# Cross-attention rewritten: row groups of 64, a shared ring of three banks, values of two key tiles in one run

### What is the reference?

```python
h = _ln(x, ln2_g, ln2_b)
q = (h @ ca_wq + ca_bq).reshape(Bx, Lx, H, HD) * scale
k = (y @ ca_wk + ca_bk).reshape(Bx, Ly, H, HD)
v = (y @ ca_wv + ca_bv).reshape(Bx, Ly, H, HD)
q = _apply_rope(q, cos[:Lx], sin[:Lx])
k = _apply_rope(k, cos[:Ly], sin[:Ly])
a = _attn(q, k, v, causal=False).reshape(Bx, Lx, E)   # softmax(q k^T) v
x = x + (a @ ca_wo + ca_bo)
```

### Which lines change?

The cross-attention gets a function of its own, fully unrolled. Each head has 32 rows: one for the shift, 24 for the parts of the features, the rest zero. Four heads fill 128 rows. Scores are contracted over 64 rows (two heads), with the other head's rows of the queries set to zero by a parity mask: two copies of the queries instead of four. The maxima products alternate between the two row groups of 64, as do the two score products of a key tile. The negated maxima are written into the query source and the queries are transposed a second time (S), in place of the maxima's own transpose. All transposes, maxima products and output products (Q, S, K, M, O, A, P) go through one ring of three banks in a fixed order. Values of two key tiles are issued together at each odd key tile, behind the scores of the tile two ahead, and the transposes stand behind those values.

```diff
+def cross_attention(nc, xs, norm, w, b, q_hi, q_lo, kv_dram, wo, bo, consts, identf):
...
+    PAIRS = NI // 2
+    FIRST, LAST_PAIR = {}, {}
+    left = iter(range(PAIRS))
+    for kt in range(KT):
+        FIRST[kt] = next(left)
+        if kt in (3, 7, 11):
+            LAST_PAIR[kt] = next(left)
+    assert next(left, None) is None
+    KEYS_AT = {3: 0, 5: 1, 7: 2, 9: 3}
+    SHIFTED_KT, VALUES_KT, ATTENTION_KT, PROJECT_KT, QUERY_KT = 1, 1, 3, 5, 11
+    def closes(s):
+        return s >= 1 and (s - 1) % G1 == G1 - 1
+    RING = []
+    for s in range(-3, TASKS):
+        for kt in range(KT):
+            if 0 <= s + 2 < TASKS:
+                RING += [("M", s + 2, 2 * FIRST[kt]), ("M", s + 2, 2 * FIRST[kt] + 1)]
+            if kt == SHIFTED_KT and 0 <= s + 1 < TASKS:
+                RING.append(("S", s + 1))
+            if kt == VALUES_KT and s >= 1:
+                RING.append(("O", s - 1))
+            if kt in KEYS_AT and s + 3 < TASKS:
+                RING.append(("K", s + 3, KEYS_AT[kt]))
+            if kt == QUERY_KT and s + 3 < TASKS:
+                RING.append(("Q", s + 3))
+            if kt == ATTENTION_KT and closes(s):
+                RING.append(("A", s - 1))
+            if kt == PROJECT_KT and closes(s):
+                RING.append(("P", s - 1))
+            if kt in LAST_PAIR and 0 <= s + 2 < TASKS:
+                RING += [("M", s + 2, 2 * LAST_PAIR[kt]), ("M", s + 2, 2 * LAST_PAIR[kt] + 1)]
+    RING += [("O", TASKS - 1), ("A", TASKS - 1), ("P", TASKS - 1)]
+    AT_RING = {u: i for i, u in enumerate(RING)}
+    BY_DVE = ("M", "O", "P")
+    DVE_DONE = {u: sum(v[0] in BY_DVE for v in RING[:i + 1]) for i, u in enumerate(RING)}
+    ACT_DONE = {u: i + 1 - DVE_DONE[u] for i, u in enumerate(RING)}
+    NRING = 3
...
+        st = [ctx.enter_context(nc.psum_tensor(f"{name}_st{i}", [P, 1024], F32)) for i in range(2)]
+        ring = [ctx.enter_context(nc.psum_tensor(f"{name}_ring{i}", [P, 512], F32)) for i in range(NRING)]
+        pO = ctx.enter_context(nc.psum_tensor(f"{name}_pO", [P, 512], F32))
...
+        def product(m):
+            return m // (NCH * HG), m // HG % NCH, m % 2 * 2 + m // 2 % 2
+        def bank(use):
+            return ring[AT_RING[use] % NRING]
+        def filled(use):
+            return AT_RING[use] + 1
...
+            def take(use):
+                i = AT_RING[use]
+                if i >= NRING:
+                    before = RING[i - NRING]
+                    if before[0] in BY_DVE:
+                        pe.wait_ge(r_dve, DVE_DONE[before])
+                    else:
+                        pe.wait_ge(r_act, ACT_DONE[before])
+                return bank(use)
+            def turn_keys(t, i):
+                if not 0 <= t < TASKS:
+                    return
+                pe.wait_ge(keys_ready, t // 2 + 1)
+                to = take(("K", t, i))
+                for n, kt in enumerate(range(TG * i, min(TG * i + TG, KT))):
+                    wd = kw(kt)
+                    last = nc.tensor.transpose(to[:, n * P:n * P + wd],
+                                               ksrc[0:wd, t // 2 % 2, kt, t % 2 * HG:t % 2 * HG + HG, :].rearrange("p j r -> p (j r)"),
+                                               identf[0:wd, 0:wd])
+                last.then_inc(r_mm, 1)
+            def turn_queries(t, what):
+                if not 0 <= t < TASKS:
+                    return
+                if what == "Q":
+                    pe.wait_ge(q_split, t // G1 + 1)
+                else:
+                    pe.wait_ge(m_neg, t + 1)
+                to, g = take((what, t)), t % G1
+                for qt in range(QT):
+                    last = nc.tensor.transpose(to[:, qt * P:(qt + 1) * P],
+                                               qsrc[:, t // G1 % 2, qt, HG * g:HG * (g + 1), :].rearrange("p j r -> p (j r)"), identf[:])
+                last.then_inc(r_mm, 1)
+            def maxima_products(t, pair):
+                if not 0 <= t < TASKS:
+                    return
+                for m in (2 * pair, 2 * pair + 1):
+                    qt, c, j = product(m)
+                    rows = slice(64 * (j // 2), 64 * (j // 2) + 64)
+                    if m == 0:
+                        pe.wait_ge(r_act, ACT_DONE["Q", t])
+                    to = take(("M", t, m))
+                    nc.tensor.matmul(to[:, 0:CH], QM[rows, t % 2, j % 2, qt * P:(qt + 1) * P],
+                                     KX[rows, t % G1, CSTART[c]:CSTART[c] + CH], start=True, stop=True).then_inc(r_mm, 1)
+            def key_scores(t, kt):
+                if not 0 <= t < TASKS:
+                    return
+                i = unit(t, kt)
+                if kt == 0:
+                    pe.wait_ge(r_act, ACT_DONE["S", t])
+                if i >= 2:
+                    pe.wait_ge(ex, i - 1)
+                wd = kw(kt)
+                for hp in range(2):
+                    rows = slice(64 * hp, 64 * hp + 64)
+                    last = nc.tensor.matmul(st[i % 2][0:wd, hp * 512:(hp + 1) * 512], KX[rows, t % G1, kt * P:kt * P + wd],
+                                            QS[rows, t % 2].rearrange("p v q -> p (v q)"), start=True, stop=True)
+                last.then_inc(st_mm, 1)
+            def values(t, kt):
+                if t < 0:
+                    return
+                i = unit(t, kt)
+                pe.wait_ge(ex, i + 1)
+                if kt == 0:
+                    pe.wait_ge(v_ready, t // 2 + 1)
+                    if t:
+                        pe.wait_ge(o_ev, t)
+                wd = kw(kt)
+                for j in range(HG):
+                    last = nc.tensor.matmul(pO[32 * j:32 * j + 32, 0:LQ], V[0:wd, t // 2 % 2, kt, t % 2 * HG + j, :],
+                                            pT[0:wd, i % 4, j * LQ:(j + 1) * LQ], start=kt == 0, stop=kt == KT - 1)
+                last.then_inc(pv, 1)
+            def turn_values(t):
+                pe.wait_ge(o_ev, t + 1)
+                to = take(("O", t))
+                for qt in range(QT):
+                    last = nc.tensor.transpose(to[:, qt * P:(qt + 1) * P], OT[:, qt * P:(qt + 1) * P], identf[:])
+                last.then_inc(r_mm, 1)
...
+            for s in range(-3, TASKS):
+                if s == 0:
+                    key_scores(0, 0)
+                    key_scores(0, 1)
+                for kt in range(KT):
+                    maxima_products(s + 2, FIRST[kt])
+                    if s >= 0:
+                        if kt + 2 < KT:
+                            key_scores(s, kt + 2)
+                        else:
+                            key_scores(s + 1, kt + 2 - KT)
+                    if kt % 2:
+                        values(s, kt - 1)
+                    if kt % 2 or kt == KT - 1:
+                        values(s, kt)
+                    if kt == SHIFTED_KT:
+                        turn_queries(s + 1, "S")
+                    if kt == VALUES_KT and s >= 1:
+                        turn_values(s - 1)
+                    if kt in KEYS_AT:
+                        turn_keys(s + 3, KEYS_AT[kt])
+                    if kt == QUERY_KT:
+                        turn_queries(s + 3, "Q")
+                    if kt == ATTENTION_KT and closes(s):
+                        turn_output(s - 1)
+                    if kt == PROJECT_KT and closes(s):
+                        project_output(s - 1)
+                    if kt in LAST_PAIR:
+                        maxima_products(s + 2, LAST_PAIR[kt])
...
+            def probabilities(t, kt):
+                if t < 0:
+                    return
+                i = unit(t, kt)
+                act.wait_ge(st_mm, i + 1)
+                nc.scalar.activation(pT[0:kw(kt), i % 4, :], st[i % 2][0:kw(kt), :], ACT.Exp).then_inc(ex, 1)
+            def keys_copy(t, i):
+                if not 0 <= t < TASKS:
+                    return
+                act.wait_ge(r_mm, filled(("K", t, i)))
+                lo, hi = TG * i * P, min(TG * (i + 1) * P, LK)
+                nc.scalar.copy(KX[:, t % G1, lo:hi], bank(("K", t, i))[:, 0:hi - lo]).then_inc(r_act, 1)
+            def queries_copy(t):
+                if not 0 <= t < TASKS:
+                    return
+                act.wait_ge(r_mm, filled(("Q", t)))
+                for v in range(2):
+                    last = nc.scalar.activation(QM[:, t % 2, v, :], bank(("Q", t))[:, 0:LQ], ACT.Copy, scale=parity[:, v:v + 1])
+                last.then_inc(r_act, 1)
+            def shifted_copy(t):
+                if not 0 <= t < TASKS:
+                    return
+                act.wait_ge(r_mm, filled(("S", t)))
+                for v in range(2):
+                    last = nc.scalar.activation(QS[:, t % 2, v, :], bank(("S", t))[:, 0:LQ], ACT.Copy, scale=parity[:, v:v + 1])
+                last.then_inc(r_act, 1)
+            def values_copy(t):
+                act.wait_ge(pv, (t + 1) * KT)
+                if t:
+                    act.wait_ge(r_mm, filled(("O", t - 1)))
```

(220 more changed lines are left out.)

### What does the profiler show before the change?

How to read it: one execution, slowest core, us unless ns; L and a number is a source line. 1 busy time by engine, 2 the same in 40 slices (tenths; PEclk the granted TensorE clock), 3 DMA queues, 4 the chain that set the end, 5 groups by cost and what they waited for, 6 DMA issues and landing times. The chain is left out here.

```text
span 2971.3 us, 60230 instructions
## 1 busy us (share of the span) xinstructions
PE 2821.5 (95%) x20328; PEld 2090.1 (70%) x20328; DVE 2008.0 (68%) x4113; ACT 1687.3 (57%) x4020; POOL 329.2 (11%) x488
## 2 busy tenths in 40 slices
PE   7999999999999999999999994996999999999998
PEld 6888888888888887888888883664555555555554
DVE  5666665666665665666666667777887877788772
ACT  4555655565555555555555552664465656566565
POOL 1101002002002002002002004222111111011100
PEclk9999999999999999999999997998999999999999
DMA  2010000100100100100100000001000000000000
GB/s 73 10 33 6 28 15 5 39 4 5 39 4 5 39 4 7 39 4 6 39 4 8 27 0 15 1 0 34 24 24 2 23 24 1 24 24 23 2 1 23
DMA packets 34769, 51.03 MB, mean 17 GB/s; under 512 B 4200, under 2 KB 31216, under 8 KB 32624
## 3 DMA queue, kind: packets, MB, share of 16 engines
q1 hardware_dynamic: 34672, 49.61, 5.1%
HBM read 26.53 MB, written 14.68 MB: 14 GB/s over the span
## 5 line engine op out<-in xcount | busy, mean ns | idle before, releaser
L636 DVE TENSOR_REDUCE mx<-S 128x1 f32<-128x402 f32 x1024 | 572.5, 572 | 409.6 <-PE S L348 407.5
L532 ACT ACTIVATE prob<-S,negm 128x402 f32<-128x402 f32 (+1 forms) x1024 | 604.6, 594 | 249.2 <-DVE negm L639 247.8
L1375 DVE TENSOR_REDUCE ca_mxc<-ca_mb 128x1 f32<-128x402 f32 x960 | 539.4, 574 | 167.4 <-PE ca_mb L1161 137.7
L439 PE MATMUL tb<-identf,prob 128*128 128x128 f32 (+1 forms) x3328 | 503.4, 274 | 4.8 <-ACT prob L532 4.8
L439 PEld LDWEIGHTS tb<-identf,prob 128*128 128x128 f32 (+1 forms) x3328 | 407.7, 140 | 83.4 <-issue 24.2
L1335 ACT ACTIVATE ca_pT<-ca_st 128x1024 f32<-128x1024 f32 (+1 forms) x416 | 421.6, 1034 | 75.6 <-PE ca_st L1178 75.3
L346 PE MATMUL S<-cTh,qh 128*128 128x402 f32 x1024 | 427.9, 418 | 10.6 <-ACT prob L532 6.6
L540 ACT COPY pT<-tb 128x512 f32<-128x512 f32 (+1 forms) x512 | 215.5, 421 | 380.0 <-PE tb L439 380.0
L645 DVE COPY pT<-tb 128x512 f32<-128x512 f32 x512 | 349.1, 682 | 112.1 <-PE tb L439 112.1
L372 PE MATMUL pO<-pT,V 128*64 128x256 f32 (+1 forms) x3328 | 399.7, 385 | 0.0
L1161 PE MATMUL ca_mb<-ca_KX,ca_QX 128*128 128x402 f32 x960 | 377.5, 409 | 20.4 <-issue 17.8
(11 more groups left out here) (224 smaller groups left out, 3202.8 us busy)
## 6 DMA issues: line engine op xcount, KB each, us to landing
kv_scratch<-kv SPq DMA_DIRECT2D x8, 1664.0 KB, 6.7
ca_kvb<-kv_scratch SPq DMA_DIRECT2D x8, 1664.0 KB, 6.9
Mr<-M SPq DMA_DIRECT2D x64, 128.0 KB, 2.0
ctx_tok<-in_ctx SPq DMA_DIRECT2D x8, 768.0 KB
out<-xs SPq DMA_DIRECT2D x4, 256.0 KB, 2.3
wq_sb<-in_L_xattn_wq SPq DMA_DIRECT2D x1, 512.0 KB, 3.8
wk_sb<-in_L_xattn_wk SPq DMA_DIRECT2D x1, 512.0 KB, 4.6
wv_sb<-in_L_xattn_wv SPq DMA_DIRECT2D x1, 512.0 KB, 5.1
```

What stands on the lines that cost most here:

```text
L439: last = nc.tensor.transpose(tb[g % 2][0:w, i * P:(i + 1) * P], prob[:, k % 2, kt * P:kt * P + w], identf[:])
L532: nc.scalar.activation(prob[:, k % 2, c * CH:c * CH + CH - lo], S[:, c, lo:CH], ACT.Exp, bias=negm[:, k % 2:k % 2 + 1], accum_out=dens[:, ...
L636: nc.vector.reduce_max(mx4[:, k % 2, c:c + 1], S[:, c, 0:CH], AX.X).then_inc(mx_c, 1)
L1375: nc.vector.reduce_max(mxc[:, g % 2, qt, j, c:c + 1], bank[:, 0:CH], AX.X).then_inc(c_red, 1)
```

### How fast was the old version?

| | before |
|---|---|
| median of 3 runs | 2971.64 us (2959.24 to 2985.28) |
| span of the profiled execution | 2971.3 us |
| TensorE busy | 2821.5 us (95%) |
| VectorE busy | 2008.0 us (68%) |
| ScalarE busy | 1687.3 us (57%) |
| GpSimd busy | 329.2 us (11%) |

### Faster or slower?

Run time went up by 8.8%.

The changed kernel takes 3230.8 us (median of 4 runs, 3229.1 to 3244.2) against 2974.7 us for the kernel before in the same comparison: a ratio of 1.0877 (95% interval 1.0833 to 1.0922), some 256 us slower.

A forecast was written before the change was run, and what follows sets the result against it. A loop through ScalarE and TensorE in the cross-attention was taken to set the pace at 29 us per task, 2.7 more than before; 2971 + 29 x 2.7 gave about 3050 us, range 2965 to 3125.

The forecast's parts named there:

- The main cause: Cross-attention, odd key tiles: ScalarE must copy late-issued transposes before its next exponential, making a task 2.7 us longer.
- the loop: Cross-attention, through ScalarE and TensorE: two exponentials, scores, two runs of values, transposes, copy; summed to 29 us per task.
- four transposes: Cross-attention, transposes of keys or queries behind the values: about 1.1 us until their copy starts.
- three pairs of a task: Cross-attention, three of a task's pairs of key tiles: 4.9 us each.
- the thirteenth tile and the pair next to it: Cross-attention, near a task's end: 1.2 us for the thirteenth tile, 4.7 for a pair with query transposes.
- Row groups: Cross-attention, 64-row products: if alternating groups overlap, maxima and score products cost about half, TensorE some 19 us per task.
- The way to the other side: Cross-attention: overlap, and ScalarE's waits fitting under VectorE's 19 to 20 us, give about 2790 us; faster by over 1%: 0.15.

### Why the prediction had the direction right and the size wrong

**The main cause, as forecast.** The prediction said that the new order ties ScalarE to TensorE: at odd key tiles ScalarE's next instruction is a copy of transposes that TensorE issues only after that tile's exponential, the next scores and the values of two tiles. The trace shows this, with 3.07 us of waiting ahead of each copy of keys; a task grew from 26.3 to 34.6 us, and 29 such tasks make 241 of the 256 us lost. Moving the copies behind the next exponential, and nothing else, took the kernel from 3230.8 to 2952.0 us, slightly under the kernel before, with the unrolled steps, the 64-row products, the ring and the run of two values all still in it. That is the cause of the loss: 279 us hang on where ScalarE's copies stand, the fall of the clock included. What the other edits gave back (193 us with the transposes moved ahead, 198 us with the values tile by tile) does not add to this.

**The step that failed: the loop was summed at the full clock.** The prediction added durations of the kernel before, where the granted clock in this stage was 0.97 to 1.00, and got 29 us a task and 3050 us. At full clock this was right: from the pieces of the changed kernel that ran at 1.00, and a run with added products, a task is estimated at 29.2 us. But in the changed kernel the clock is about 0.73, switching between 1.00 and 0.50; the run of two values then takes 1.93 us instead of 1.07, four transposes 1.12 instead of 0.66, and as both are on the loop a pair of tiles takes 5.98 us instead of 4.61. A task takes 34.6 us. Of the 8.3 us lost per task some 2.9 are the loop at full clock, which was forecast, and some 5.4 the clock, which was put at nothing in the sum and in the range: 29 x 5.4 = 157 us, most of the 181 us by which the time passed 3050. A run with added work shows the price of the clock by itself: with four extra products in each even key tile, mostly where TensorE had waited, the clock was 1.00 and the time fell by 123 us to 3108.2, although the products cost the loop some 1.2 us a task; that is still 4.6% over the kernel before.

**Terms of the loop.** That the sum fits at full clock is in part luck, since two errors cancel. The prediction put four transposes, until their copy starts, at 1.1 us, having read a row of four as two; at full clock it is 0.70 us (2515.48 to 2516.18), so that three pairs of a task take 4.61 us where 4.9 were forecast, 0.9 us too much in all. Against that, the thirteenth tile and the pair next to it were put at 1.2 + 4.7 us and take 2.5 + 4.3, the 4.3 being known only from the run with added products: 0.9 us too little. Some 0.55 us of it (2466.84 - 2466.57 + 0.28) are ScalarE's copy of the finished values and its wait, which the sum left out.

**Row groups.** The prediction left open whether products of the two row groups overlap. They do: two products of 64 x 402 take 0.35 us together at full clock, what one of 128 x 402 took before (0.35 us). The Trainium skill says so ("TensorEngine Tiling (Array Packing)", "Key Properties": tiles operate independently), and this trace agrees. TensorE was thus made faster at work that was no longer on the path.

**The way to the other side.** The prediction put a faster outcome at 2790 us, with TensorE at some 19 us a task and VectorE's 19 to 20 us as the next bound. No run came near it. In the fastest one TensorE was busy for 93% of a task of 24.2 us, 22.5 us by its modelled busy time, so that the 19 us are shown nowhere. With the transposes moved ahead of the values the kernel still took 3037.4 us: ScalarE's copies still waited 1.96 us each, and a second loop appears, in which VectorE has nothing to reduce for 1.65 us while TensorE does transposes, scores and the run of two, and TensorE then waits for one of three banks. With the values issued tile by tile as well it took 2920.2 us, 24.2 us a task. Beside the copies, the run of two values cost 198 us in the changed order, mostly through the clock: with the values alone issued one tile at a time the kernel took 3032.8 us, and a pair of key tiles at full clock 4.44 us instead of 4.61.

**What stays open.** Why the clock falls. The 64-row products are not enough to do it: they were in every experiment, and the clock was 0.97 to 0.98 with the copies later and 1.00 in most of the stage with the values one by one. TensorE's wait of 1.2 us at one place is not enough either: with values tile by tile it is still 1.22 us, and the clock is 0.90 to 1.00. Added work there restores the clock, and breaking up the run of two restores most of it. The Trainium skill ("TensorE: Matmul & The Clock Gate", "The HAM clock gate") has two levels, 1.2 and 2.4 GHz, and an idle engine falls to the lower; the two levels agree with the 0.50 and 1.00 seen here, but that idleness alone made the engine fall no run here shows. Whether more than three banks would open the second loop is not tested.

### What carries over to other kernels?

When a copy is placed in an engine's program, follow its producer back to that same engine's last output: if the chain between them has TensorE work that could stand elsewhere, the engine idles for all of it, every time (3.07 us a copy here), and putting the copy one instruction later may be worth more than a faster product. Merging short runs into a longer one saves at the seams (values took 0.57 us to the next work for one tile and 1.00 for two), but everything that waits behind the run waits longer; look for what stands behind it first. And when a change gives TensorE new waits, sum its loop at both levels of the clock, and widen the range to hold the lower.

### What did the runs show of the hardware that was not expected?

- More work made the kernel faster: four extra products in each even key tile raised the granted clock of the stage from about 0.73 to 1.00 and took 123 us off the time (3230.8 to 3108.2).
- Within single tasks the clock moved between 1.00 and 0.50, with no wait of TensorE's products longer than 1.23 us in the list of waits; with the values issued tile by tile the longest wait was the same 1.2 us, and the clock was 1.00 in most stretches of 100 us (0.90 in the lowest).
